# Four weight-multiply stages of a graph network: groups of 500 rows, transposes one group ahead, query split shared with ScalarE

## The diff under test

`product` is rewritten. Groups are four windows (500 rows) at width 128, three windows at width 384, the last group one window; the loops are written out, so that TensorE reads the source directly and the copy into a fixed buffer is gone. The transposes of group i are issued ahead of the multiplies of group i-1. The transposed rows, the transposes' banks and the product's banks are double. In qkv the split of the queries lags the emptying by one and two groups: ScalarE makes the two rounded copies, VectorE the two differences, the second of which is written as bf16 directly.

```diff
-        BATCH = 5
-
-        def product(title, source, weight, width, prepare, prepare_root, finish, store, after=None):
+        def product(title, source, weight, width, prepare, prepare_root, finish, store, split=None):
+            each = 4 if width <= D else 3
+            groups = [(w, min(each, NW - w)) for w in range(0, NW, each)]
             with stage(title) as (sb, sem):
-                st = sb("st", [WN, BATCH, D])
-                hT = sb("hT", [D, BATCH, WN])
+                hT = sb("hT", [D, 2, each * WN])
+                def rows_at(i):
+                    n = groups[i][1]
+                    if width <= D:
+                        return bank(2 + i % 2, WN, n * width).rearrange("p (w c) -> p w c", w=n)
+                    return banks(2 + 3 * (i % 2), 512, n, WN, width)
+
+                def free_after(eng, sem_, i):
+                    if i >= 2:
+                        eng.wait_ge(sem_, i - 1)
                     @block.vector
                     def _(dve):
                         link = Chain(dve, link_sem)
+                        v = nc.vector
                         prepare(dve, link, squared, rooted)
                         dve.sem_inc(ready, 1)
-                        dve.sem_inc(finished, 1)
-                        with dve.Fori(0, NW // BATCH) as g:
-                            dve.wait_ge(mixed, g + 2)
-                            finish(g, banks(3, stride, BATCH, WN, width), spare).then_inc(finished, 1)
-                            if after:
-                                after(dve, g, finished, after_sem)
+                        for i in range(len(groups) + (2 if split else 0)):
+                            if i < len(groups):
+                                w, n = groups[i]
+                                dve.wait_ge(mixed, i + 1)
+                                finish(slice(w, w + n), rows_at(i), spare).then_inc(finished, 1)
+                            if split and 1 <= i <= len(groups):
+                                w, n = groups[i - 1]
+                                dve.wait_ge(rounded[0], i)
+                                full, parts, rest = split(slice(w, w + n))
+                                v.tensor_tensor(rest, full, parts[0], ALU.subtract).then_inc(subtracted, 1)
+                            if split and i >= 2:
+                                w, n = groups[i - 2]
+                                dve.wait_ge(rounded[1], i - 1)
+                                full, parts, rest = split(slice(w, w + n))
+                                v.tensor_tensor(parts[2], rest, parts[1], ALU.subtract)
                     @block.scalar
                     def _(act):
                         prepare_root(act, squared, rooted)
-                        act.wait_ge(ready, 1)
-                        with act.Fori(0, NW // BATCH) as g:
-                            act.wait_ge(turned, g + 1)
-                            act.copy(st[:, :, :], source[:, bass.ds(g * BATCH, BATCH), :]).then_inc(picked, 1)
-                            act.wait_ge(turned, g + 2)
-                            act.wait_ge(mixed, g + 1)
-                            act.copy(hT[:, :, :], banks(0, 256, BATCH, D, WN)).then_inc(turned_out, 1)
+                        for i in range(len(groups) + (2 if split else 0)):
+                            if i < len(groups):
+                                n = groups[i][1]
+                                act.wait_ge(turned, i + 1)
+                                free_after(act, mixed, i)
+                                act.copy(hT[:, i % 2, 0:n * WN], bank(i % 2, D, n * WN)).then_inc(turned_out, 1)
+                            if split and 1 <= i <= len(groups):
+                                w, n = groups[i - 1]
+                                act.wait_ge(finished, i)
+                                full, parts, rest = split(slice(w, w + n))
+                                act.copy(parts[0], full).then_inc(rounded[0], 1)
+                            if split and i >= 2:
+                                w, n = groups[i - 2]
+                                act.wait_ge(subtracted, i - 1)
+                                full, parts, rest = split(slice(w, w + n))
+                                act.copy(parts[1], rest).then_inc(rounded[1], 1)
                     @block.tensor
                     def _(pe):
-                        pe.sem_inc(turned, 1)
-                        pe.sem_inc(mixed, 1)
-                        with pe.Fori(0, NW // BATCH) as g:
-                            pe.wait_ge(picked, g + 1)
-                            for i in range(BATCH):
-                                last = nc.tensor.transpose(bank(0, D, WN, i * 256), st[:, i, :], ident[0:WN, 0:WN])
-                            last.then_inc(turned, 1)
-                            pe.wait_ge(turned_out, g + 1)
-                            pe.wait_ge(finished, g + 1)
-                            for i in range(BATCH):
-                                o = bank(3, WN, width, i * stride)
-                                last = nc.tensor.matmul(o, hT[:, i, :], weight, start=True, stop=True)
-                            last.then_inc(mixed, 1)
+                        pe.wait_ge(ready, 1)
+                        for i in range(len(groups) + 1):
+                            if i < len(groups):
+                                w, n = groups[i]
+                                free_after(pe, turned_out, i)
+                                for k in range(n):
+                                    last = nc.tensor.transpose(bank(i % 2, D, WN, k * WN), source[:, w + k, :], ident[0:WN, 0:WN])
+                                last.then_inc(turned, 1)
+                            if i >= 1:
+                                m = i - 1
+                                n = groups[m][1]
+                                pe.wait_ge(turned_out, m + 1)
+                                free_after(pe, finished, m)
+                                o = rows_at(m)
+                                for k in range(n):
+                                    last = nc.tensor.matmul(o[:, k, :], hT[:, m % 2, k * WN:(k + 1) * WN], weight, start=True, stop=True)
+                                last.then_inc(mixed, 1)
                     @block.sync
                     def _(sp):
-                        with sp.Fori(0, NW // BATCH) as g:
-                            sp.wait_ge(finished, g + 2)
-                            moves = store(bass.ds(g * BATCH, BATCH), spare)
+                        for i, (w, n) in enumerate(groups):
+                            sp.wait_ge(finished, i + 1)
+                            moves = store(slice(w, w + n), spare)
                             for o, a in moves:
                                 move(sp, o, a, stored)
...
-        def split_queries(dve, g, finished, after_sem):
...
-            split_columns(link, w, 0, D, H[:, w, :])
+        def split_queries(w):
+            return qmw[:, w, 0:D], [qm3w[i][:, w, 0:D] for i in range(3)], H[:, w, :]
```

More of the change, by code:

```diff
@@ L586, in subtract_parts @@
                 v.tensor_tensor(held3[:, h, 2, :], rest[:, h, :], held3[:, h, 1, :], ALU.subtract)
-        BATCH = 5
-        def product(title, source, weight, width, prepare, prepare_root, finish, store, after=None):
+        def product(title, source, weight, width, prepare, prepare_root, finish, store, split=None):
+            each = 4 if width <= D else 3
+            groups = [(w, min(each, NW - w)) for w in range(0, NW, each)]
             with stage(title) as (sb, sem):
-                st = sb("st", [WN, BATCH, D])
-                hT = sb("hT", [D, BATCH, WN])
+                hT = sb("hT", [D, 2, each * WN])
                 spare = sb("spare", [WN, NW, D]) if width > D else None
                 ready, squared, rooted, link_sem = sem("ready"), (sem("squared"), sem("centred")), (sem("rooted"), sem("squares")), sem("link")
-                picked, turned, turned_out = sem("picked"), sem("turned"), sem("turned_out")
+                turned, turned_out = sem("turned"), sem("turned_out")
                 mixed, finished, stored = sem("mixed"), sem("finished"), sem("stored")
-                after_sem = sem("after")
-                stride = 256 if width <= 256 else 512
+                rounded, subtracted = [sem("rounded_high"), sem("rounded_middle")], sem("subtracted")
+                def rows_at(i):
[6 more added lines that the diff above has]
+                        eng.wait_ge(sem_, i - 1)
                 with nc.Block() as block:
@@ L643, in _ @@
                     @block.sync
                     def _(sp):
-                        with sp.Fori(0, NW // BATCH) as g:
-                            sp.wait_ge(finished, g + 2)
-                            moves = store(bass.ds(g * BATCH, BATCH), spare)
+                        for i, (w, n) in enumerate(groups):
+                            sp.wait_ge(finished, i + 1)
+                            moves = store(slice(w, w + n), spare)
```

(21 more changed lines are left out.)

## The computation

```python
h = jnp.maximum(_layernorm(x), 0.0)
# layer 0: the half of W1 that meets the node rows, gathered along 53125 edges
h0 = jax.nn.relu(concatenate([h[src], edge_pe]) @ W1 + b1)      # rows0:  H @ W1[0:128] + b1
# layer 1
h1 = h @ W                                                       # rows1:  H @ W, scaled by dinv
# layer 3
qkv = h @ qkv_w.T + qkv_b; q, k, v = jnp.split(qkv, 3, axis=1)   # qkv:    width 384
x = x + attn_out @ out_w.T + out_b                               # output: the last stage
```

## Baseline

| what | value |
|---|---|
| time, median of three runs | 4745.51 us (4739.7 to 4746.4) |
| profiled execution: its own time, its span | 4738.49 us, 4736.8 us |
| busy over the span: TensorE, VectorE, ScalarE | 74%, 72%, 28% |
| loop of rows0, first copy to last emptying | 757.87 to 777.00 us |
| loop of rows1, first to last multiply | starts at 1499.4 and 1512.7 us |
| loop of qkv, first copy to last part of the split | 3729.21 to 3773.88 us |
| loop of output, first copy to last emptying | 4713.77 to 4732.90 us |
| mean granted TensorE clock, 757 to 782 us | 0.70 of full speed |
| mean granted TensorE clock, 3729 to 3790 us | 0.72 of full speed |

### Its profile

The page is one execution under the profiler, slowest core; times in us unless marked ns, Lnnn a source line. Parts: engine busy times, 40 slices in busy tenths (PEclk is TensorE's granted clock), DMA queues, the critical chain, the costliest instruction groups (busy, mean ns, idle before and its releaser), DMA issues. The chain is left out here.

```text
span 4736.8 us, 126897 instructions
## 1 busy us (share of the span) xinstructions
PE 3528.4 (74%) x30677; PEld 2901.4 (61%) x30678; DVE 3409.0 (72%) x11442; ACT 1313.8 (28%) x6395; POOL 3036.5 (64%) x3323
## 2 busy tenths in 40 slices
PE   0477104999995888854999699978999378886676
PEld 0011003777764555544999699978999267775675
DVE  9999303444443777769999799989999667766666
ACT  0000002333322444422222332223222122221564
POOL 2877774766641777743777577766777177774554
PEclk9999655555556555557999799989999655555788
DMA  6222222333330222231111211122111255555332
GB/s 174 42 44 44 47 44 57 78 74 74 73 40 22 53 53 52 53 44 38 52 52 52 49 52 52 52 44 58 52 52 53 46 155 155 154 153 104 91 97 70
DMA packets 317082, 325.55 MB, mean 69 GB/s; under 512 B 122274, under 2 KB 264525, under 8 KB 316887
## 3 DMA queue, kind: packets, MB, share of 16 engines
q0 software_dynamic: 105584, 203.98, 19.1%
q1 hardware_dynamic: 211428, 120.77, 9.4%
HBM read 252.62 MB, written 71.43 MB: 68 GB/s over the span
## 5 line engine op out<-in xcount | busy, mean ns | idle before, releaser
L766 POOL DMA_INDIRECT hop_gbuf<-table,hop_slot x1122 | 1072.7, 956 | 509.1 <-issue 281.9
L766 POOL DMA_INDIRECT layer_gbuf<-table,layer_slot x880 | 830.1, 943 | 499.8 <-issue 241.9
L1206 DVE TENSOR_TENSOR acc<-PS,acc 125x129 f32 (+3 forms) x2640 | 652.1, 286 | 404.3 <-PE PS L1035 224.4
L962 PE MATMUL PS<-held,hop_nodes 125*128 125x128 bf16 x14850 | 929.0, 220 | 0.5 <-DVE hop_nodes L1144 0.5
L962 PEld LDWEIGHTS PS<-held,hop_nodes 125*128 125x128 bf16 x14850 | 881.5, 98 | 10.5 <-DVE hop_nodes L1144 1.7
L318 POOL DMA_INDIRECT dst_rows<-places_rowbuf,places_placebuf x425 | 518.0, 1219 | 217.8 <-issue 217.8
L766 POOL DMA_INDIRECT scores_gbuf<-tab_kv,scores_slot x440 | 429.1, 975 | 226.2 <-issue 125.5
L1035 PE MATMUL PS<-layer_hm,layer_S 128*125 128x130 f32 (+1 forms) x1760 | 532.4, 457 | 38.3 <-DVE acc L1206 27.4
L852 ACT COPY hop_lt<-PS 96x256 bf16<-96x256 bf16 x660 | 242.8, 368 | 1017.5 <-PE PS L979 966.0
L1035 PE MATMUL PS<-hop_hm,hop_S 128*125 128x129 f32 x2640 | 451.0, 295 | 58.1 <-DVE acc L1206 50.7
L1144 DVE TENSOR_SCALAR hop_nodes<-lines,node_id 125x384 bf16 (+1 forms) x1650 | 474.8, 340 | 8.6 <-issue 5.0
(11 more groups left out here) (351 smaller groups left out, 6498.3 us busy)
## 6 DMA issues: line engine op xcount, KB each, us to landing
edge_v<-scores_gbuf SPq DMA_DIRECT2D x220, 128.0 KB, 2.6
attend_gbuf<-edge_v SPq DMA_DIRECT2D x220, 128.0 KB
hop_gbuf<-table,hop_slot POOLq DMA_INDIRECT x1122
dst_rows<-places_zeros SPq DMA_DIRECT2D x1, 14960.0 KB, 46.7
layer_rows<-dst_rows SPq DMA_DIRECT2D x220, 68.0 KB, 1.9
layer_gbuf<-table,layer_slot POOLq DMA_INDIRECT x880
scores_gbuf<-tab_kv,scores_slot POOLq DMA_INDIRECT x440
dst_rows<-places_rowbuf,places_placebuf POOLq DMA_INDIRECT x425, 2.9
```

The costliest lines, as they stand in the source:

```text
L766: pool.indirect_dma_start(out=gbuf[:, p, k, :], out_offset=None, in_=table, in_offset=bass.IndirectOffsetOnAxis(ap=slot[:, p, k:k + 1], ax ...
L962: last = nc.tensor.matmul(local_at[:, b * P:(b + 1) * P], nodes[:, p, i, b * P:(b + 1) * P], held3[:, w0 + i, c, :], start=False, stop=(w0 ...
L1206: v.tensor_tensor(a, summed_at(p, WIDTH)[:, k, :], a, ALU.add).then_inc(added, 1)
```

## On the chip

New time over old: 0.9927, so faster.

The changed kernel takes 4707.02 us (median of four runs, 4704.81 to 4714.27), the kernel before in the same comparison 4742.99 us: ratio 0.9927, 95% interval 0.9910 to 0.9944, so between 27 and 43 us less, 36 by the medians.

What follows compares the result with a forecast made beforehand. Barriers separate the stages, so loop savings add up: 4 us each in rows0, rows1 and output, 12 in all, plus 15 in qkv, make 27; 4745.5 less 27 gives about 4718 us, range 4705 to 4731.

Steps and rivals of the forecast that it cites:

- What a loop of `product` loses or gains is added to the whole: All four stages: barriers separate them, so each loop's saving counts in full; 27 us in sum.
- The old loop as a chain of one engine after another: Loop of rows0 before the change: 18.2 us, TensorE working 13.5, the rest ScalarE's copies and hand-overs, about 1 us per turn.
- A clock that rises about as late as before: rows0, rows1, output: some 12 windows at 0.75 us and 13 at 0.41, about 14.5 us; 4 us saved in each.
- About 29 us for the loop of qkv, 15 saved: Loop of qkv, 44.7 us before: double banks and the split on two engines let emptying and split overlap the multiplies.
- The way to the other side: All four stages: fetching written-out loops and 78 stores for 50 eat 12 us more than overlap gives, 4757 us; slower: 0.03.
- If only the clock stays low throughout, still some 13 us are saved: Whole kernel: milder case where TensorE's clock stays low throughout; some 13 us still saved.

## Review

### Why the prediction was right

The forecast was 4718 us, 4705 to 4731, and faster at 0.88; the measured time is 4707.02, in the lower part of the range. The main cause is that TensorE waits less. In the four stages that `product` makes (rows0, rows1 and output with a weight 128 wide, qkv with one 384 wide) its idle time fell from 49.7 to 20.8 us and its working time from 64.4 to 56.4, so that the stages took 77.18 us instead of 114.10. At width 128, where 15.1 of the 21.1 us saved are waits and 5.9 faster work, the order of issue is what does it: with the transposes again issued right before their own multiplies, and all else of the change kept, the three stages together took 78.72 us, against 67.93 before the change and 46.86 after. In qkv that order is worth 6.0 of the 15.85 us; the second set of banks and the shared split carry the rest.

- "What a loop of `product` loses or gains is added to the whole": right. The four stages, each from rows ready to the next stage, lost 36.9 us, and the medians differ by 36.0. The rest of the kernel took 4623 to 4636 us in eight profiled executions, with no order by kernel; against that spread, agreement to 1 us is in part luck.
- The old loop as a chain of one engine after another, with about 1 us of waiting in each turn: right. In the stage rows0 (23.11 to 15.98 us) the five waits for ScalarE's copy out of PSUM, 0.77 us each, are gone, 3.85 us; the first transposes start 0.11 us after the rows are ready instead of 1.10, because the copy into a fixed buffer is gone; and TensorE's own time fell from 13.53 to 11.32 us. That makes 7.05 of the 7.13.
- A clock that rises about as late as before, hence about 14.5 us of work and 4 us saved in each of rows0, rows1 and output: this is the term that was mis-sized: the 14.5 us of TensorE's work in such a stage. TensorE needed 11.32, 10.01 and 11.59 us, and the stages lost 7.13, 6.86 and 7.08, together 21.1 where I had 12. The clock did not rise as late as before: in rows0 and output it rose from 1.2 to 2.4 GHz 5.6 and 6.2 us after the first transpose, before the change about 10 us after it. In rows1 it rose after 3.0 us instead of 5.3. I had treated the moment of the rise as given, though the change alters what TensorE does ahead of it. That breaks can hold the clock down was shown in two steps: with the transposes not ahead, TensorE paused 0.67 us in every 3.57 us, and the granted clock was 0.50 of full speed through all three stages of width 128 (18.67 us of work instead of about 11); with two useless multiplies per group in those pauses, it rose 3 to 6 us after the first transpose, and the three stages together fell from 78.7 to 59.0 us although TensorE had more to do. That the kernel before rose late for the same reason is argued from this and not shown by itself: its breaks were other ones, and the moment of the rise scatters by 3 us among stages of the same code. The Trainium skill's page "TensorE: Matmul & The Clock Gate" (section "What's actually happening") says that the slow state is the default and activity releases it; the traces agree, with 11.3 us of work where TensorE ran through and 18.7 where it paused.
- About 29 us for the loop of qkv, 15 saved: right. The stage went from 46.17 to 30.32 us, 15.85 less; the loop alone, from first transpose to last part of the split, took 28.3 us. A group takes 2.58 us where I had 2.7, and the slow start lasted 5.5 us where I had 9. The reason given, that both the second set of banks and the shared split are needed, was shown by taking each away: with one set of product banks qkv took 38.49 us, with the split on VectorE alone 45.08, and with the transposes not ahead 36.34. These costs are 8.2, 14.8 and 6.0 us, more than 15.85 together: the three open one chain, and what is left as the longest engine sets the pace. VectorE's eight passes alone make 1.44 us per window, the pace of the kernel before; with ScalarE's two copies it is 0.86.
- The way to the other side, written-out loops that stall on being fetched as new code, and 78 stores in place of 50: neither shows. The instruction queue moved 30 packets (0.49 MB) instead of 28 (0.46 MB), and TensorE has no idle time between the first transpose and the last multiply in any of the three stages of width 128. From the last work of VectorE to the next stage it took 3.97 us instead of 3.65 in rows0 and 1.96 instead of 1.16 in qkv, so that more stores cost little at the end of these stages.
- "If only the clock stays low throughout, still some 13 us are saved" was not put to the test: in no run did the clock stay low while TensorE ran through.

### What to carry to other kernels

Where an engine's speed depends on its own activity, as TensorE's did here, a short wait can cost twice, once as the wait and once as slower work. When a change closes breaks, do not take the moment at which the clock rises from the old kernel; read the rate of the same instruction early and late in the stage. In a chain of engines ask which one sets the pace once the waits are gone: in qkv the new order and the double banks together saved 1.1 us of 46.17 while the split stayed on VectorE, and 15.85 with the split shared. So such parts are best changed together and undone one at a time, and each stage is read by itself: here a total that came out even hid a loss of 10.8 us and a gain of 9.8. When two profiled spans differ by another amount than the timed runs, sum the changed stages alone.

### What the runs showed of the hardware

- Pauses as short as 0.67 us, after 2.9 us of work each, kept TensorE's clock at 1.2 GHz for 23 us, in three stages out of three. That it was the pauses is shown by filling them with work: the clock then rose after 3 to 6 us. In the kernel before, with pauses of 0.77 us after 3.5 us of work, the clock did rise, after about 10 us in rows0 and output and 5.3 in rows1; and in qkv with the transposes not ahead, with pauses of 0.56 us after 4.8 us of work, it rose after 10.7 us. Why it never rose in the one and did in the others stays open.
- In the runs with useless multiplies ahead of the loop, the clock held across a pause of 1.35 us, and was lost in pauses of 1.9 to 3.8 us or at most 2.1 us after them.
- The same code in the three stages of width 128 took 14.6 to 16.3 us, depending on when the clock rose (3.0 to 6.2 us after the first transpose). A single stage's length is uncertain by that much.
